# Finishing the last graph by halves of its nodes in a GNN layer kernel

## What was changed

For graph 1 of the last pair, from the candidate's products on, everything is cut into two halves of 256 nodes: products (`gates_n_end`), `q_end`, the tanh (`new_state_end`), `state_end`, transposes and the norm's statistics, each half in a PSUM bank of its own. Graph 0 of the last pair is transposed ahead of those products, its statistics come ahead of `q_end`, and its variance behind both halves' `q_end`. The factor of the kept state goes from VectorE to ScalarE. Graph 1's variance, its power and its shift still cover all four blocks at once. In the last normalisation ScalarE writes blocks 0 and 1, and VectorE blocks 2 and 3, which needs no shift; one store of the whole graph waits for both.

```diff
@@ sync
-            for s in range(2):
-                store(PAIRS - 1, s)
+            store(PAIRS - 1, 0)
+            sync.wait_ge(end_out, 2)
+            sync.dma_start(out[G - 1:G].rearrange("a (b p) d -> p (a b) d", p=P), outN[1][:]).then_inc(out_stored[1], 16)
@@ tensor
+            def gates_n_end(par, half):
+                half_of = lambda parts: tuple(v[:, half * HALF:(half + 1) * HALF] for v in parts)
...
+                split3(bank(END_HN_BANK[half])[:, 0:HALF], whhh[:, cols(2)], whhl[:, cols(2)], x, True, True).then_inc(end_hn, 1)
+                o = bank(END_IN_BANK[half])[:, 0:HALF]
+                split3(o, wihh[:, 0, cols(2)], wihl[:, 0, cols(2)], xc, True, False)
+                split3(o, wihh[:, 1, cols(2)], wihl[:, 1, cols(2)], nm, False, True).then_inc(end_in, 1)
...
                 gate(pair, par, 1, GATE_Z, first)
-                gates_n(pair, par, 1, first)
+                if last:
+                    transpose_y1_first()
+                    gates_n_end(par, 0)
+                    gates_n_end(par, 1)
+                else:
+                    gates_n(pair, par, 1, first)
...
             pair_loop(pe, body)
-            transpose_y1(PAIRS - 1, 0)
-            transpose_y1(PAIRS - 1, 1)
+            transpose_y1_end(0)
+            transpose_y1_end(1)
@@ scalar
+            def state_factor_end():
+                act.wait_ge(tz_ok, after(PAIRS - 1, 1))
+                nc.scalar.activation(kept_factor[1], tz[1], ACT.Copy, scale=0.5, bias=1.5).then_inc(factor_ok, 1)
...
+            def out_norm_end():
+                act.wait_ge(shift1_ok, after(PAIRS - 1, 1))
+                act.wait_ge(out_stored[1], loaded(PAIRS - 2))
+                for b in range(2):
+                    i = nc.scalar.activation(outN[1][:, b, :], bank(END_Y1_BANK[0])[:, b * D:(b + 1) * D], ACT.Identity,
+                                             bias=shift1[1][:, b:b + 1], scale=rstd1[1][:, b:b + 1])
+                i.then_inc(end_out, 1)
...
             pair_loop(act, body)
-            new_state(PAIRS - 1, 1)
-            for s in range(2):
-                out_norm(PAIRS - 1, s, True)
+            new_state_end(0)
+            new_state_end(1)
+            out_norm_first()
+            out_norm_end()
@@ vector
+            def out_norm_end():
+                dve.wait_ge(rstd1_ok, after(PAIRS - 1, 1))
+                dve.wait_ge(out_stored[1], loaded(PAIRS - 2))
+                for b in range(2):
+                    i = nc.vector.tensor_scalar(outN[1][:, 2 + b, :], bank(END_Y1_BANK[1])[:, b * D:(b + 1) * D], mv1[1][:, 2 + b, 0:1],
+                                                rstd1[1][:, 2 + b:3 + b], ALU.subtract, ALU.mult)
+                i.then_inc(end_out, 1)
+            def q_end(half):
+                h = slice(half * HALF, (half + 1) * HALF)
...
+                nc.vector.scalar_tensor_tensor(q1[1][:, h], bank(END_HN_BANK[half])[:, 0:HALF], bhh[:, 2:3], tr1[1][:, h], ALU.add, ALU.mult).then_inc(end_q1, 1)
...
+                nc.vector.tensor_tensor(q2[1][:, h], bank(END_IN_BANK[half])[:, 0:HALF], q1[1][:, h], ALU.add).then_inc(end_q2, 1)
+            def state_end(half):
...
+                nc.vector.scalar_tensor_tensor(minus_new[1][:, h], tz[1][:, h], 1.0, nT[1][:, h], ALU.subtract, ALU.mult).then_inc(end_minus, 1)
...
+                nc.vector.scalar_tensor_tensor(y1[1][:, h], minus_new[1][:, h], -0.5, kept[1][:, h], ALU.mult, ALU.add).then_inc(end_y1, 1)
...
                 gate_r_out(pair, 1)
-                state_factor(pair, 1)
-                if not last:
+                if last:
+                    norm_first_stats()
+                    q_end(0)
+                    q_end(1)
+                    norm_variance(0)
+                else:
+                    state_factor(pair, 1)
                     far_lo(pair + 1, 0)
                     far_lo(pair + 1, 1)
-                new_state_in(pair, 1)
-                if not last:
+                    new_state_in(pair, 1)
...
             pair_loop(dve, body)
-            second_norm(PAIRS - 1, 0)
-            state_out(PAIRS - 1, 1)
+            state_end(0)
+            state_end(1)
+            norm_end_stats(0)
             second_shift(PAIRS - 1, 0)
-            second_norm(PAIRS - 1, 1)
+            norm_end_stats(1)
+            norm_variance(1)
             second_shift(PAIRS - 1, 1)
+            out_norm_end()
```

More of the change, by code:

```diff
@@ L169, in gnn_kernel @@
         CONV1_BANK, LAST_MSG_BANK, ROWS_BANK, GATHER_BANK = 6, 7, 6, (6, 7)
+        HALF = N // 2
+        END_HN_BANK, END_IN_BANK, END_Y1_BANK, END_FIRST_BANK = (2, 5), (3, 1), (6, 7), 4
         GATE_R, GATE_Z, GATE_HN, GATE_IN = range(4)
@@ L204, in gnn_kernel @@
             sem(x) for x in "r_mm z_mm hn_mm in_mm tr_ok tz_ok tr1_ok q1_ok q2_ok n_ok factor_ok kept_ok minus_ok y1_ok y1_mm".split())
+        end_hn, end_in, end_q1, end_q2, end_n, end_minus, end_y1, end_y1_mm, end_out = (
+            sem(x) for x in "end_hn end_in end_q1 end_q2 end_n end_minus end_y1 end_y1_mm end_out".split())
         mv1_ok, var1_ok, rstd1_ok, shift1_ok, out_ok = (sem(x) for x in "mv1_ok var1_ok rstd1_ok shift1_ok out_ok".split())
@@ L437, in gates_n, with transpose_y1_first, transpose_y1_end @@
                 split3(bank(GATE_IN), wihh[:, 1, cols(2)], wihl[:, 1, cols(2)], (nmh[s][:], nml[s][:]), False, True).then_inc(in_mm, 1)
+            def gates_n_end(par, half):
+                half_of = lambda parts: tuple(v[:, half * HALF:(half + 1) * HALF] for v in parts)
+                if half == 0:
+                    pe.wait_ge(q1_ok, after(PAIRS - 1, 0))
+                    pe.wait_ge(q2_ok, after(PAIRS - 1, 0))
+                else:
+                    pe.wait_ge(tz_ok, after(PAIRS - 1, 1))
+                x, xc, nm = half_of((x1h[par][1], x1l[par][1])), half_of((xch[1], xcl[1])), half_of((nmh[1], nml[1]))
+                split3(bank(END_HN_BANK[half])[:, 0:HALF], whhh[:, cols(2)], whhl[:, cols(2)], x, True, True).then_inc(end_hn, 1)
+                o = bank(END_IN_BANK[half])[:, 0:HALF]
+                split3(o, wihh[:, 0, cols(2)], wihl[:, 0, cols(2)], xc, True, False)
+                split3(o, wihh[:, 1, cols(2)], wihl[:, 1, cols(2)], nm, False, True).then_inc(end_in, 1)
+            def transpose_y1_first():
+                pe.wait_ge(y1_ok, after(PAIRS - 1, 0))
+                for b in range(NB):
+                    mm = nc.tensor.transpose(bank(END_FIRST_BANK)[:, b * P:(b + 1) * P], y1[0][:, b * P:(b + 1) * P], ident)
+                mm.then_inc(y1_mm, 1)
+            def transpose_y1_end(half):
+                pe.wait_ge(end_y1, half + 1)
+                for b in range(2):
+                    at = half * HALF + b * P
+                    mm = nc.tensor.transpose(bank(END_Y1_BANK[half])[:, b * P:(b + 1) * P], y1[1][:, at:at + P], ident)
+                mm.then_inc(end_y1_mm, 1)
             def transpose_y1(pair, s):
@@ L586, in message_out, with new_state_end, out_norm_first, out_norm @@
                 nc.scalar.activation(msg[:, s, :, 0:D], msg[:, s, :, 0:D], ACT.Relu).then_inc(msg_ok, 1)
-            def out_norm(pair, s, last):
+            def state_factor_end():
+                act.wait_ge(tz_ok, after(PAIRS - 1, 1))
+                nc.scalar.activation(kept_factor[1], tz[1], ACT.Copy, scale=0.5, bias=1.5).then_inc(factor_ok, 1)
+            def new_state_end(half):
+                act.wait_ge(end_q2, half + 1)
+                h = slice(half * HALF, (half + 1) * HALF)
+                nc.scalar.activation(nT[1][:, h], q2[1][:, h], ACT.Tanh, bias=bih[:, 2:3]).then_inc(end_n, 1)
+            def out_norm_first():
+                act.wait_ge(shift1_ok, after(PAIRS - 1, 0))
+                act.wait_ge(out_stored[0], loaded(PAIRS - 2))
+                scaled_blocks(outN[0], bank(END_FIRST_BANK).rearrange("p (b d) -> p b d", b=NB), rstd1[0], shift1[0]).then_inc(out_ok, 1)
+            def out_norm_end():
[5 more added lines that the diff above has]
+                i.then_inc(end_out, 1)
+            def out_norm(pair, s):
                 act.wait_ge(shift1_ok, after(pair, s))
[L590 to L593, removed]
+                act.wait_ge(mixedl_ok, after(pair + 1, s))
                 scaled_blocks(outN[s], bank(Y1_BANK[s]).rearrange("p (b d) -> p b d", b=NB), rstd1[s], shift1[s]).then_inc(out_ok, 1)
@@ L642, in body @@
                 if not first:
-                    out_norm(pair - 1, 0, False)
-                    out_norm(pair - 1, 1, False)
+                    out_norm(pair - 1, 0)
+                    out_norm(pair - 1, 1)
                 conv2_out(pair, 0, first)
@@ L669, in body @@
                 gate_z_out(pair, 1)
-                if not last:
+                if last:
+                    state_factor_end()
+                else:
                     far_hi(pair + 1, 1, False)
@@ L916, in second_norm, with norm_first_stats, norm_end_stats @@
                 norm(pair, s, blocks(bank(Y1_BANK[s])), mv1, stats1, rstd1, mv1_ok, var1_ok)
```

(37 more changed lines are left out.)

## The program it belongs to

```python
x = layernorm(x + relu(adj_norm @ x @ W.T + b))       # first layer
# second layer, for each graph; x_in joins a convolution and an all-pairs gather
gi = x_in @ w_ih.T + b_ih
gh = x @ w_hh.T + b_hh
r = sigmoid(gi_r + gh_r)
z = sigmoid(gi_z + gh_z)
n = tanh(gi_n + r * gh_n)                             # the candidate
y = x + (1 - z) * n + z * x
out = layernorm(y)                                    # mean and variance over the 128 features
```

## Where the time went without the edit

| | |
|---|---|
| time, median of 3 | 460.45 us |
| profiled execution | 461.43 us, span 459.6 us |
| TensorE (PE) busy | 417.5 us, 91% |
| VectorE (DVE) busy | 354.8 us, 77% |
| ScalarE (ACT) busy | 258.3 us, 56% |
| GpSimd (POOL) busy | 156.1 us, 34% |

### One profiled run, no edit

The page is one execution under the profiler, slowest core; times in us unless marked ns, Lnnn a source line. Parts: engine busy times, 40 slices in busy tenths (PEclk is TensorE's granted clock), DMA queues, the critical chain, the costliest instruction groups (busy, mean ns, idle before and its releaser), DMA issues.

```text
span 459.6 us, 7872 instructions
## 1 busy us (share of the span) xinstructions
PE 417.5 (91%) x2608; PEld 353.5 (77%) x2608; DVE 354.8 (77%) x890; ACT 258.3 (56%) x526; POOL 156.1 (34%) x141
## 2 busy tenths in 40 slices
PE   1565769999999999999999999999999999999990
PEld 1564768789977898789877998789878997789580
DVE  1157958589886998789877998789778988699744
ACT  3215666175746676376736666467727574665533
POOL 1244004232453317231553236222643245331212
PEclk9965879999999999999999999999999999999996
DMA  7942019020571018210752038100842053000101
GB/s 247 329 178 69 1 34 342 15 69 1 201 235 47 24 53 293 105 58 0 260 174 68 0 123 291 65 23 0 306 127 68 0 197 122 0 0 1 46 0 46
DMA packets 37124, 48.50 MB, mean 106 GB/s; under 512 B 1520, under 2 KB 18416, under 8 KB 36976
## 3 DMA queue, kind: packets, MB, share of 16 engines
q1 hardware_dynamic: 37104, 48.25, 30.5%
HBM read 44.05 MB, written 4.19 MB: 105 GB/s over the span
## 4 chain that ended last, share of the span: by engine, by line
PE 82%; DVE 6%; issue 3%; ACT 3%; POOL 2%; DMA 1%; DVEq 0%; POOLq 0%; ACTq 0%; SPq 0%
PE ps L304 16%; PE ps L305 16%; PE ps L306 16%; PE ps L321 12%; PE ps L407 10%; PE ps L348 3%; PE ps L312 3%; PE ps L328 2%; PE ps L400 2%; PE ps L443 1%; PE ps L358 1%; DMA adjN<-in_adjN 1%; DVE w2l L1019 1%; POOL rstd L1077 1%; ACT xN L510 1%
## 5 line engine op out<-in xcount | busy, mean ns | idle before, releaser
L304 PE MATMUL ps<-sig_h,w2h 128*128 128x256 f32 x320 | 94.6, 296 | 1.5 <-DVE w2l L1019 1.5
L305 PE MATMUL ps<-sig_l,w2h 128*128 128x256 f32 x320 | 92.3, 289 | 0.0
L306 PE MATMUL ps<-sig_h,w2l 128*128 128x256 f32 x320 | 92.3, 288 | 0.0
L1077 POOL TENSOR_TENSOR rstd<-rstd,neg_half 128x4 f32<-128x4 f32 x32 | 47.4, 1480 | 90.4 <-DVE rstd L722 90.4
L321 PEld LDWEIGHTS ps<-yd,adjT 128*128 128x128 f32 x512 | 63.0, 204 | 10.3 <-issue 9.1
L321 PE MATMUL ps<-yd,adjT 128*128 128x128 f32 x512 | 63.4, 288 | 6.5 <-DVE yd L732 6.5
L304 PEld LDWEIGHTS ps<-sig_h,w2h 128*128 128x128 f32 x320 | 62.4, 195 | 4.4 <-issue 4.1
L305 PEld LDWEIGHTS ps<-sig_l,w2h 128*128 128x128 f32 x320 | 62.1, 194 | 0.3
L306 PEld LDWEIGHTS ps<-sig_h,w2l 128*128 128x128 f32 x320 | 62.2, 194 | 0.0
L510 ACT ACTIVATE xN<-xN,shift,rstd 128x128 f32<-128x128 f32 x64 | 26.4, 485 | 61.6 <-DVE shift L727 61.6
L407 PE MATMUL ps<-em,msg 128*128 128x512 f32 x128 | 57.4, 592 | 0.0
(11 more groups left out here) (129 smaller groups left out, 927.5 us busy)
## 6 DMA issues: line engine op xcount, KB each, us to landing
adjN<-in_adjN SPq DMA_DIRECT2D x16, 1024.0 KB, 5.5
adjT<-in_adjT SPq DMA_DIRECT2D x16, 1024.0 KB, 7.3
xT<-in_xT SPq DMA_DIRECT2D x16, 256.0 KB, 5.4
xN<-in_xN SPq DMA_DIRECT2D x16, 256.0 KB, 2.7
out<-mixed SPq DMA_DIRECT2D x16, 256.0 KB, 2.4
em<-in_w2T SPq DMA_DIRECT2D x1, 1088.0 KB, 12.0
gate_tiles<-in_staged SPq DMA_DIRECT2D x1, 640.0 KB, 10.4
first_weights<-in_first_weights SPq DMA_DIRECT2D x1, 128.0 KB, 2.1
```

Of the source, the lines that this page charges most:

```text
L304: nc.tensor.matmul(o, wh, parts[0], start=start, stop=False)
L305: nc.tensor.matmul(o, wh, parts[1], start=False, stop=False)
L306: return nc.tensor.matmul(o, wl, parts[0], start=False, stop=stop)
L1077: nc.gpsimd.tensor_tensor(out_, src, neg_half[:, 0:out_.shape[1]], ALU.pow).then_inc(done, 1)
```

## On the chip

New time over old: 0.996, so close to no change.

The changed kernel takes 458.50 us (median of 11 runs, 457.48 to 459.93) against 460.45 us before (11 runs, 460.01 to 461.42): a ratio of 0.996, 95% interval 0.9947 to 0.9973, so 1.95 us faster, with an interval of 1.24 to 2.44 us (one minus the ratio's bounds, times 460.45). The executions of one kernel lie in two groups, some 1.0 us apart before and 1.5 us after, and the profiled execution of before (461.43 us) is of the upper one, that of after (458.61 us) of the lower one.

A forecast was written before the change was run, and what follows sets the result against it. TensorE sets the pace overall, but VectorE's queue and then a chain of single instructions set the end. Terms 0.4 + 0.75 + 0.1 - 0.1 = 1.15 us gave 459.3 us, range 458.7 to 460.3 us.

The forecast's parts named there:

- Where the change acts, and the direction: Behind TensorE's last gate products, at most the last 10 us or so move; faster by 1.15 us, 0.25% of the time.
- Behind the state: After graph 1's new state the gain is plain: statistics, ScalarE's blocks and transposes shorten; power and store stay on the path.
- 0.4 us of statistics: Behind the last transposes only half of the statistics, 0.89 us for four blocks, still follows, saving about 0.4 us.
- 0.75 us of ScalarE's blocks: In the last normalisation ScalarE's four blocks of 1.50 us become two, beside two on VectorE, saving 0.75 us.
- 0.1 us of transposes: Behind the last state two transposes less give back perhaps 0.1 us.
- The step that failed: Up to the new state little gain: second half's state ends between 0.2 us earlier and 0.4 us later than 451.64 us.
- The price of a half: On VectorE a 512-wide step takes 0.69 us, about 0.15 us of it fixed, so a half about 0.42 us.
- the 0.6 us that four steps cut in two add to VectorE's queue: Up to the state, halves pay the fixed cost twice, adding some 0.6 us to VectorE's queue.
- everything ahead of the last pair as constant: Everything ahead of the last pair's candidate stays as it was, so only the last 10 us or so can move.

## Looking back

### Why the prediction was right in kind and too small

**The main cause.** The kernel is faster because the chain of single instructions behind TensorE's last gate products became 1.4 to 1.6 us shorter. From the start of graph 1's last z gate, which stands ahead of everything changed and is called the mark here, to the end of the span it took 15.86 us before and 14.46 us after in the two profiles; with filler products, whose results nobody uses and which kept TensorE's clock full at the last transposes of both, 15.80 and 14.19 us. Two parts carry it. Sharing the last normalisation is worth 0.7 us: with that part alone undone the end took 15.1 us. Halves are worth 1.0 us: with candidate, state and transposes whole again it took 15.5 us. The clock plays into that: with everything whole it had fallen to half ahead of the four transposes (1.12 us, where fillers made it 0.60), an estimated 0.5 us, and the changed kernel lost 0.27 us in the same way (14.46 against 14.19 us). At the full clock in both the halves are worth about 0.8 us (15.0, an estimate, against 14.19 us). Moving graph 0's transposes and statistics ahead, and the factor of the kept state to ScalarE, alone brought the state forward by 0.11 us (7.79 against 7.90 us behind the mark), and the kernel that had only this and the sharing lost more than that in those slower transposes, which is why the two parts sum to more than the whole.

**Where the change acts, and the direction:** right. Nothing ahead of the last pair's candidate is touched, and the gain lies in the end.

**Behind the state**, the prediction summed 0.4 us of statistics, 0.75 us of ScalarE's blocks and 0.1 us of transposes, 1.25 us. With the clock full in both, state to last statistics went from 1.64 to 1.03 us (0.61 less, 0.5 predicted), and the last normalisation from 1.51 to 0.81 us (0.70 less, 0.75 predicted): 1.31 us, right.

**The step that failed: the state would end about as late as before, centred on 0.1 us later.** It ended 0.27 us earlier (7.63 against 7.90 us behind the mark; 0.31 us with fillers). The price of a half was right, 0.42 us against 0.69, and so were the 0.6 us that four steps cut in two add to VectorE's queue (0.35 us in the q steps that feed the tanh, 0.24 in those of the state). The Trainium skill, "VectorE: DVE Perf Modes", section "The TRN2 errata", says that an instruction on SBUF operands pays a fixed cost and gives (N + 151)/0.96 ns for an fp32 `tensor_tensor` add; the state's steps, of another operation but on SBUF operands too, agree at both widths, 0.69 us at 512 and 0.42 at 256. What I left out is that the half steps also fill waits. With everything whole but graph 0's work moved, VectorE stood idle 0.29 us ahead of the first q step, where the profile names no cause, and 0.22 us ahead of the second, waiting for TensorE's last product; then the first step of the state had the whole tanh ahead of it, which ended at 448.33 us, and began 6.36 us behind the mark (448.36 - 442.00). With halves VectorE has no such wait from the first q step to the end of the state, and that step began 5.96 us behind the mark (448.30 - 442.34). So the halves won 0.4 us there and paid back the 0.24 us in the steps of the state. I had added the fixed cost to a queue that was not full. With halves it is full: the first half's tanh had ended at 447.40 us, but graph 0's variance (0.38 and 0.17 us) still stood ahead of the state's first step. Moving it behind the state might give up to 0.6 us more (447.70 to 448.30 us), an estimate that no run tested.

**The time moved more than the end: the range was also too narrow.** The sum of the end would give about 459.05 us (460.45 - 1.40), inside the range; the median was 458.50, and the range stopped at 458.7. So the step above does not by itself put the time outside the range. The prediction took everything ahead of the last pair as constant, which is true of the program and not of its executions. The mark lies between 442.00 and 443.80 us in seven profiles of kernels that are alike up to there, and TensorE's mean granted clock in the first 70 us divides them: 0.78 in the four with the mark at 443.74, 443.18, 443.80 and 443.51 us, 0.83 to 0.85 in the three with it at 442.34, 442.26 and 442.00 us. From 70 to 440 us it was 1.00 in all seven. The changed program is on both sides of that divide (443.51 us with fillers in its end, 442.34 without), so it does not cause it. The mean clock of a whole execution does not give its time by itself, though: among 25 executions of the kernel before, those at 0.958 took 459.86 to 461.88 us. The remaining 0.55 us of the 1.95 (0.34 us if the end is worth 1.61) lie inside the interval of the measurement (1.24 to 2.44 us) and their cause stays open: neither chance nor a slower end in other executions of the kernel before was shown.

### What to carry to other kernels

At the end of a program no other work hides an instruction, so cutting the last steps in two can pay twice: the next engine starts on the first half, and waits for the second half's input are filled; count both against the fixed cost, and charge that cost only where the queue of the engine is full. Split a last elementwise step between engines that stand idle (here each read a PSUM bank of its own; one bank for both was not tried). Compare traces from a mark ahead of the change, and take the spread of the kernel's own times into the range: two profiles of one kernel can differ by more than the change.

### What the runs showed of the hardware that was not expected

**The clock in the first 70 us.** Here TensorE often waits (in the kernel before it was busy for 40.46 of the 70 us, against 367.85 of the next 370), and its granted clock falls to 0.50 (1.2 GHz of 2.4) in several stretches, not at the same places in every execution. The seven profiles show two patterns: from 20 to 30 us the mean clock was 0.66 in the four with the late mark and 0.83 in the three with the early one. In that stretch, 32 instructions for the first layer's second graph, in the kernel before and in the changed one (stretch, length, busy us of PE, PEld, DVE, ACT and POOL, granted clock, DMA share, GB/s):

```profile
20.00:30.00 10.00, 6.70 (x32) 6.54 (x32) 4.29 (x19) 0.31 (x1) 5.21 (x5) 0.66 0.81 306
```

```profile
20.00:30.00 10.00, 5.38 (x32) 5.21 (x32) 4.97 (x22) 0.31 (x1) 5.56 (x6) 0.83 0.87 320
```

The same products took 6.70 us at a mean clock of 0.66 and 5.38 us at 0.83: 1.32 us, near the 1.40 us by which the marks of these two differ. That the pattern decides in which group an execution's time falls was not shown. The Trainium skill, "TensorE: Matmul & The Clock Gate", Part 1, says that the window in which the chip looks at TensorE's activity runs freely and does not start with the kernel, so that the place of a transition varies from run to run; the places do differ between these profiles, but what sets them no run here shows.

**The same at the end.** Ahead of the last transposes TensorE waits some 2 to 3 us for the state. In the kernel before the clock fell at about 452.2 us, behind the start of the transposes (0.71 us for four), with the whole state at about 449.3 us, ahead of them (1.12 us), though the waits were alike (3.19 and 3.08 us). A difference of 0.4 us between two variants of a program's end can be this alone.

**A small product in fp32 is two instructions.** 32 filler products of 128x128 appear as 64 matmuls in 7.31 us, about 0.23 us for each product at the full clock. I had reckoned with about half of that: 24 of them for a wait of 3.2 us.
